# Summing softmax denominators with a one-column product, and moving the g products, in an eight-core convolution and attention kernel

### What is the reference?

```python
g_x = _proj(x, Wg, bg).transpose(0, 2, 1)
theta_x = _proj(x, Wt, bt).transpose(0, 2, 1)
phi_x = _proj(x, Wp, bp)
f = jnp.einsum('bnd,bdm->bnm', theta_x, phi_x)
f_div_C = jax.nn.softmax(f, axis=-1)
y = jnp.einsum('bnm,bmd->bnd', f_div_C, g_x)
W_y = jnp.einsum('od,bdhw->bohw', Ww, y) + bw[None, :, None, None]
return W_y + x
```

### What was edited?

Each transpose of `turn_z` becomes a product of the same 128x128 piece of `zsum` with one column of ones, so that the 128 partial sums are added in the product; four columns of a bank hold the result. `sum_z` and `invert` (one reciprocal for two blocks) become `invert_z`, one reciprocal of 128x4 from PSUM for each block. Between the layers, the g products of chunk c now stand beside the slots of chunk c, two to seven, where before those of chunks 2 and 3 stood beside the slots of chunks 0 and 1; the wait for the last x1 moves from slot 12 to slot 16, the last projection from behind slot 11 to behind slot 13. The low parts of chunks 6 and 7 are made by GpSimd from a copy that ScalarE writes from PSUM, in place of VectorE.

```diff
+def plain_part(nc, act, both, c):
+    if c == CHUNKS - 1:
+        act.wait_ge(both.low_ready, c)
+    nc.scalar.activation(both.zeros[:].rearrange("p a b -> p (a b)"), both.ps[:, both.proj_bank(c), :],
+                         ACT.Identity, bias=both.const["bias"][:, 0:1]).then_inc(both.plain_ready, 1)
+
+def low_part_late(nc, pool, both, c):
+    cols = slice(c * CH, (c + 1) * CH)
+    pool.wait_ge(both.plain_ready, c - CHUNKS + 3)
+    pool.wait_ge(both.low_ready, c)
+    nc.gpsimd.tensor_tensor(both.low[:, cols], both.zeros[:].rearrange("p a b -> p (a b)"),
+                            both.high[:, cols].bitcast(F32), ALU.subtract).then_inc(both.low_ready, 1)
...
                     finish_x1(6)
                     high_part(nc, act, both, 6)
+                    plain_part(nc, act, both, 6)
                     finish_x1(7)
...
-        rz = sb("rz", [P, 4, PER_CORE])
-        zq = sb("zq", [P, 2, 4, PER_CORE])
+        rz = sb("rz", [P, 2, 4, PER_CORE])
...
         @block.gpsimd
         def _(pool):
-            pool.wait_ge(x1_ready, CHUNKS)
+            low_part_late(nc, pool, both, 6)
+            low_part_late(nc, pool, both, 7)
+            pool.wait_ge(low_ready, CHUNKS)
...
                 for i in range(4):
-                    mm = nc.tensor.transpose(ps[:, ring_bank("turn", f), i * P:(i + 1) * P],
-                                             zsum[:, i * P:(i + 1) * P], ident)
+                    mm = nc.tensor.matmul(ps[:, ring_bank("turn", f), i:i + 1], zsum[:, i * P:(i + 1) * P],
+                                          ones[:, 0:1], start=True, stop=True)
                 mm.then_inc(z_turned_mm, 1)
...
-            G_AT = {0: 2, 1: 3, 3: 4, 4: 5, 5: 6, 6: 7}
+            G_AT = {c: c for c in range(2, CHUNKS)}
...
-                if n == 12:
+                if n == 16:
                     pe.wait_ge(x1_ready, CHUNKS)
-                if n == 20:
+                if n == 24:
                     pe.wait_ge(gt_ready, 2)
...
-                if n == 11:
+                if n == 13:
                     project(nc, pe, both, 7)
...
             high_part(nc, act, both, 7)
+            plain_part(nc, act, both, 7)
...
-            def sum_z(f):
-                p = pair_of(f)
-                dve.wait_ge(z_turned_mm, f + 1)
-                nc.vector.tensor_reduce(zq[:, p % 2, :, ORDER[f][0]], ps[:, ring_bank("turn", f), :].rearrange(
-                    "p (i k) -> p i k", i=4), AX_X, ALU.add).then_inc(zq_ready, 1)
-
-            def invert(p):
-                dve.wait_ge(zq_ready, max(PAIRS[p]) + 1)
-                if p >= 1:
-                    dve.wait_ge(rz_repeated, p)
-                nc.vector.reciprocal(rz[:], zq[:, p % 2]).then_inc(rz_ready, 1)
+            def invert_z(f):
+                p = pair_of(f)
+                dve.wait_ge(z_turned_mm, f + 1)
+                if p >= 2:
+                    dve.wait_ge(rz_repeated, p - 1)
+                nc.vector.reciprocal(rz[:, p % 2, :, ORDER[f][0]],
+                                     ps[:, ring_bank("turn", f), 0:4]).then_inc(rz_ready, 1)
...
-                if n in LOW_AFTER_SLOT:
-                    low_part(nc, dve, both, 6 + LOW_AFTER_SLOT.index(n))
```

More of the change, by code:

```diff
@@ L167, in __init__ @@
         self.low_ready = sem("low_ready")
+        self.plain_ready = sem("plain_ready")
         self.near_in = [sem(f"near_in{i}") for i in range(COPY_SEMS)]
@@ L842, in layer1_attention @@
         z_turned_mm = sem("z_turned_mm")
-        zq_ready = sem("zq_ready")
         out_mm = sem("out_mm")
@@ L857, in layer1_attention @@
         AFTER_COPY = 6
-        AFTER_Z, AFTER_RZ, AFTER_REPEAT, AFTER_SPREAD, AFTER_RZ_COPY, AFTER_OUT, AFTER_X1 = 12, 12, 14, 20, 20, 22, 22
+        AFTER_Z, AFTER_REPEAT, AFTER_SPREAD, AFTER_RZ_COPY, AFTER_OUT, AFTER_X1 = 12, 14, 20, 20, 22, 22
         LAST = BLOCKS - 1
@@ L868, in layer1_attention @@
         SCALE_AFTER_SLOT = 9
-        LOW_AFTER_SLOT = (3, 15)
         LEAD = 10
@@ L1042, in wait_turn_read @@
                 elif kind == "turn":
-                    pe.wait_ge(zq_ready, n + 1)
+                    pe.wait_ge(rz_ready, n + 1)
                 elif kind == "z":
@@ L1240, in repeat_reciprocals @@
             def repeat_reciprocals(p):
-                act.wait_ge(rz_ready, p + 1)
+                act.wait_ge(rz_ready, max(PAIRS[p]) + 1)
                 if p >= 1:
@@ L1245, in repeat_reciprocals @@
                 nc.scalar.copy(repeated[:].rearrange("p i (j n) -> p (i j) n", n=C),
-                               rz[:].rearrange("p i (j o) -> p (i j) o", o=1).broadcast_to([P, 4 * PER_CORE, C]))\
+                               rz[:, p % 2].rearrange("p i (j o) -> p (i j) o", o=1).broadcast_to([P, 4 * PER_CORE, C]))\
                     .then_inc(rz_repeated, 1)
@@ L1397, in _ @@
                     for f in z_after(g, t):
-                        sum_z(f)
-                    for p in pair_after(g, t, AFTER_RZ):
-                        invert(p)
+                        invert_z(f)
                     for p in pair_after(g, t, AFTER_OUT):
@@ L1411, in _ @@
             add_late_quad(6)
-            sum_z(LAST - 2)
-            invert(CHUNKS - 2)
+            invert_z(LAST - 2)
             add_late_quad(7)
@@ L1421, in _ @@
             add_last_quad(2)
-            sum_z(LAST - 1)
+            invert_z(LAST - 1)
             add_last_quad(3)
@@ L1425, in _ @@
             copy_last_denominator()
-            sum_z(LAST)
-            invert(CHUNKS - 1)
+            invert_z(LAST)
             scale(CHUNKS - 1)
```

### What did one profiled run look like?

The page is one execution under the profiler, slowest core; times in us unless marked ns, Lnnn a source line. Parts: engine busy times, 40 slices in busy tenths (PEclk is TensorE's granted clock), DMA queues, the critical chain, the costliest instruction groups (busy, mean ns, idle before and its releaser), DMA issues.

```text
span 581.6 us, 10046 instructions; the slowest of 8 cores (580.1 to 581.6 us)
## 1 busy us (share of the span) xinstructions
PE 556.0 (96%) x3844; PEld 316.4 (54%) x3844; DVE 483.3 (83%) x748; ACT 337.7 (58%) x636; POOL 399.9 (69%) x234
## 2 busy tenths in 40 slices
PE   8999999797989999999999999999999999999996
PEld 2346454565566556556555555556556655655442
DVE  2589888997899888878878888888878888887995
ACT  3331424133216768677666767767667776767792
POOL 3038787989603478989878798888889888888100
PEclk9999999998988999999999999999999999999999
DMA  8530000004384698798987979798797978879300
GB/s 192 134 86 2 1 3 2 3 13 97 81 190 91 136 190 162 156 199 165 189 171 156 193 142 199 163 191 162 154 203 142 199 164 172 180 154 192 72 19 18
DMA packets 14879, 74.72 MB, mean 128 GB/s; under 512 B 2352, under 2 KB 2352, under 8 KB 7344
## 3 DMA queue, kind: packets, MB, share of 16 engines
q0 software_dynamic: 8208, 59.77, 51.0%
q1 hardware_dynamic: 6336, 14.05, 9.9%
q10 hardware_dynamic: 288, 0.27, 0.2%
HBM read 5.93 MB, written 2.10 MB: 14 GB/s over the span
## 4 chain that ended last, share of the span: by engine, by line
PE 76%; DVE 11%; ACT 4%; POOL 4%; issue 3%; DMA 1%; SPq 0%; DVEq 0%; POOLq 0%; ACTq 0%
PE ps L1169 21%; PE ps L1086 20%; PE ps L1062 18%; PE ps L651 3%; DVE tmax L1288 3%; DVE prod L394 3%; POOL acc L591 3%; ACT prob L1269 2%; DVE av L439 2%; PE ps L1071 2%; DMA xw<-in_x 1%; PE ps L701 1%; PE ps L668 1%; PE ps L1106 1%; PE ps L1197 1%
## 5 line engine op out<-in xcount | busy, mean ns | idle before, releaser
L1288 DVE TENSOR_REDUCE tmax<-ps 128x1 f32<-128x512 f32 x512 | 313.8, 683 | 59.7 <-PE ps L1062 59.5
L1269 ACT ACTIVATE prob<-ps 128x512 f32<-128x512 f32 x512 | 265.3, 618 | 79.1 <-PE ps L1169 75.5
L1062 PE MATMUL ps<-ph,th 96*128 96x512 f32 x512 | 209.9, 412 | 1.2 <-DVE tmax L1288 0.5
L1169 PE MATMUL ps<-th,ph 100*128 100x512 f32 x480 | 198.7, 415 | 1.0 <-ACT prob L1269 0.3
L1169 PEld LDWEIGHTS ps<-th,ph 100*128 100x128 f32 x480 | 91.2, 190 | 77.3 <-issue 36.9
L1086 PE MATMUL ps<-prob,gt 128*32 128x512 f32 x1024 | 123.3, 598 | 0.1
L1062 PEld LDWEIGHTS ps<-ph,th 96*128 96x128 f32 x512 | 98.2, 192 | 25.0 <-DVE tmax L1288 7.2
L973 POOL TENSOR_TENSOR quads_late<-prob 128x2048 f32<-128x2048 f32 x14 | 64.3, 4593 | 14.1 <-ACT prob L1269 14.1
L591 POOL TENSOR_TENSOR acc<-acc,av 128x512 f32<-128x512 f32 x49 | 62.4, 1273 | 15.3 <-DVE attn_lo L418 6.5
L973 POOL TENSOR_TENSOR quads_early<-prob 128x2048 f32<-128x2048 f32 x8 | 36.6, 4571 | 32.6 <-ACT prob L1269 32.6
L1086 PEld LDWEIGHTS ps<-prob,gt 128*32 128x32 f32 x1024 | 26.9, 109 | 57.9 <-issue 33.9
(11 more groups left out here) (115 smaller groups left out, 525.9 us busy)
## 6 DMA issues: line engine op xcount, KB each, us to landing
quads_late<-prob POOLq DMA_DIRECT2D x28, 1024.0 KB, 7.8
quads_early<-prob POOLq DMA_DIRECT2D x15, 1024.0 KB, 7.8
quads_first<-prob POOLq DMA_DIRECT2D x14, 1024.0 KB, 8.6
xw<-in_x SPq DMA_DIRECT2D x16, 297.0 KB, 5.8
out_dram<-osb SPq DMA_DIRECT2D x8, 256.0 KB, 2.0
th<-kp SPq DMA_DIRECT2D x16, 64.0 KB, 2.0
ph<-kp SPq DMA_DIRECT2D x16, 64.0 KB, 2.0
th<-kp SPq DMA_DIRECT2D x2, 512.0 KB, 8.7
```

Source lines behind the costliest of these rows:

```text
L1062: nc.tensor.matmul(ps[:, ring_bank("slot", n), :], th[j][0:KR, q0:q0 + P], ph[j][0:KR, (k // 4) * CH:(k // 4 + 1) * CH], start=True, stop= ...
L1169: nc.tensor.matmul(ps[:, score_bank(n), :], ph[j][0:KR + ROWS, t * P:(t + 1) * P], th[j][0:KR + ROWS, cols], start=True, stop=True).then_i ...
L1269: nc.scalar.activation(prob[:, prob_slot(g, t), :], ps[:, score_bank(MT * g + t), :], ACT.Exp).then_inc(exp_done, 1)
L1288: nc.vector.tensor_reduce(tmax[:, m % 2, k % 4, k // 4:k // 4 + 1], ps[:, ring_bank("slot", n), :], AX_X, ALU.max).then_inc(max_free, 1)
```

### How long did it take before?

| what | value |
|---|---|
| time, median of 3 runs | 585.25 us (583.07 to 585.3) |
| the profiled execution's own time | 583.34 us |
| its span on the slowest core | 581.6 us |
| TensorE busy | 556.0 us, 96% |
| VectorE busy | 483.3 us, 83% |
| ScalarE busy | 337.7 us, 58% |
| GpSimd busy | 399.9 us, 69% |
| the chain that ended last | PE 76%, DVE 11%, ACT 4%, POOL 4% |

### What did the forecast say?

TensorE was taken to bound the steady part, VectorE the part between the layers. The terms +7.2 - 0.7 - 3.1 - 0.5 = +2.9 us, against runs from 583.07 to 585.3 us, gave about 587.5 us, range 583 to 591 us.

### What happened to the run time?

The edit hardly moved the run time (+0.26%).

| | before | after |
|---|---|---|
| time, median of 21 runs each | 585.25 us | 585.81 us |
| ratio, 95% interval | | 1.0026 (1.0016 to 1.0035) |
| span of the profiled execution | 581.6 us | 583.4 us |
| TensorE / VectorE busy | 556.0 / 483.3 us | 557.7 / 472.4 us |

By the ratio the kernel became about 1.5 us slower (0.0026 x 585), by its interval 0.9 to 2.0 us; the two medians lie 0.56 us apart. A few runs (one before, two after) were disturbed and far slower; the ratio leaves them out, the medians do not.

The account below looks back on a forecast made before the run.

Parts of the forecast that it names:

- Between the layers: Part between the layers: 1.3 us of g products, 0.66 us of low part and 1.1 us of VectorE idle time saved, -3.1 us.
- VectorE's saving: Steady part: the 0.68 us reduction per block taken from VectorE buys nothing, since TensorE sets the pace.
- The size of the turn: Each turn of the sums: four float32 products take 0.9 us, 0.45 us more than now; sixteen turns, +7.2 us.
- The term of 1.3 us: Between the layers: six g products of 0.22 us leave TensorE's stretch before the last accumulation, saving 1.3 us.
- The stretch at half clock: Steps right after the part between the layers: g products up to the last slot may keep the clock up, -0.5 us.
- The end: End of the kernel: VectorE's reduction of 0.70 us is on the chain and goes, -0.7 us.

### Why was the prediction right?

**The main cause.** The kernel got slower by about 1.5 us because each of 16 turns of the sums (the step that brings the softmax denominators to the partitions) takes TensorE 0.88 us where the transposes took 0.53 us, and TensorE is the engine that bounds the blocks. Over the 15 turns between the first product of g with the probabilities and the last turn that is 395.30 us in place of 390.01 us, +5.29 us or 15 x 0.353 us. With the sums changed alone the kernel took 589.04 us (ratio 1.008). With both parts of the change and products of one pass in place of two (in fp32r) it took 579.1 us (0.9908), with a turn of 0.44 us. The gains outside the blocks pay back most of it: the part between the layers alone gave 580.77 us (0.9937). The forecast had this mechanism and the direction; its sum was +2.9 us, about twice the measured +1.5 us.

**VectorE's saving is worth nothing in the blocks.** This was forecast and held. VectorE's busy time fell from 483.3 to 472.4 us, and with the sums changed alone the blocks still grew by 5.1 us, where TensorE's turns add 5.3 us.

**The size of the turn.** The forecast priced the new turn at 0.9 us, four times what a g product between the layers (L80) adds to a slot, and it measured 0.88 us. It then subtracted 0.45 us for the old turn, the piece in the chain of waits, and not 0.53 us, the distance from start to start. The new 0.9 us was such a distance; the chain shows the new turn as 0.79 us against 0.44 us. Two ways of reading were mixed, so the difference came out 0.45 us where 0.35 us was measured: 7.2 us over 16 turns in place of 5.6 us. That mis-sized term of 1.6 us is as large as the whole gap between the forecast +2.9 us and the measured +1.5 us; the smaller misses below partly cancel each other. A pass takes 0.11 us with 1, 2 or (in the g products of L80) 64 columns, so its columns do not set it; what the three share is the 128x128 load. The Trainium skill, page "TensorE: Matmul & The Clock Gate", section "LDWEIGHTS (loading the stationary operand)", lets a load take its columns divided by 1.2, in ns; for 128 columns that is an estimate of 107 ns. The trace agrees, with 0.88 / 8 = 0.11 us.

**Between the layers.** The forecast was -3.1 us: 1.3 us for six g products that leave TensorE's stretch before the last accumulation, 0.66 us for a low part that leaves VectorE, and 1.1 us for idle time of VectorE that is filled. Measured: -0.97 - 1.85 = -2.8 us. The last two terms hold in size: with the low parts back on VectorE, its stretch from the last x1 step to the negated maxima grew by 0.66 us, and the rest of the 1.85 us is 1.19 us. The forecast put the idle time ahead of x1. The trace before has it behind VectorE's own step of the last x1, where slot 12 waited until ScalarE had finished that x1 and TensorE had projected it: 1.10 us, [1.10 <-PE ps L1062] in VectorE's timeline.

The term of 1.3 us came out at 0.97 us for the median core, and at two sizes on single cores. On the four cores of each trace on which TensorE waits little or not for the x1 of chunk 6, the stretch from the first slot to VectorE's step of the last x1 fell from 9.69 us to 8.50 us, 1.19 us, near the forecast. On the four that wait for GpSimd's sum of that chunk it fell only from 10.74 to 10.17 us, 0.57 us, while TensorE's idle time in it grew from 0.6 to 1.45 us. Such a wait, on the slowest core after the change (TensorE's timeline, idle time in brackets):

```profile
146.13 0.73 PE L1080 MATMUL ps<-ph,th 96*128 96x512 f32 x2 [0.69 <-DVE av L457]
147.62 1.10 PE L72 MATMUL ps<-xb,consts 128*128 128x512 f32 x2 [0.76 <-ACT xb L514]
```

The chain of waits of the same core, L610 and L614 GpSimd's additions and scaling, L514 ScalarE's step on this x1:

```profile
142.59 1.28 POOL acc L610
...
144.01 1.26 POOL acc L610
...
145.36 1.27 POOL acc L614
...
146.66 0.82 ACT xb L514
```

**The stretch at half clock.** The matmuls right after the negated maxima ran at half clock before, and the forecast took g products up to the last slot to keep the clock up for some of it: -0.5 us. It was -1.1 us for the median core and next to nothing for the one that ends last (12.48 and 12.46 us). Before, every core took 12.45 to 13.05 us from the negated maxima to the first product of g with the probabilities. After, three cores took 10.84 us, the other five 11.51 to 12.59 us. Two cores of the changed kernel, by stretches: window, its length in us, busy us and instructions of PE, PEld, DVE, ACT and POOL, granted clock (1.00 is 2.4 GHz), DMA share, GB/s. First core 1:

```profile
168.00:170.00 2.00, 1.44 (x6) 0.69 (x6) 1.89 (x5) 0.44 (x1) 0.00 (x0) 1.00 0.92 188
170.00:175.00 5.00, 4.70 (x18) 3.19 (x19) 5.00 (x9) 3.83 (x9) 0.00 (x0) 1.00 1.03 210
```

and core 6, the slowest:

```profile
168.00:170.00 2.00, 1.42 (x6) 0.89 (x6) 2.00 (x5) 0.59 (x1) 0.00 (x0) 0.63 0.81 164
170.00:175.00 5.00, 5.00 (x12) 3.94 (x13) 3.94 (x7) 2.83 (x5) 0.00 (x0) 0.50 1.02 210
```

Core 6 falls to 1.2 GHz (0.50) after the pause of TensorE at the negated maxima, core 1 stays at 2.4 GHz (1.00) through the same pause. Since the time is that of the slowest core, a gain that only some cores have counts little for it. The gain comes with the new order of the g products, waits and projection: with the sums changed alone every core took 12.45 to 13.05 us, and with the low parts back on VectorE four cores still took 10.83 or 10.84 us. That the g products up to the last slot are what holds the clock up is only argued: the new order moved several things at once, no run moved them alone, and why some cores keep the clock stays open.

**The end.** The forecast was -0.7 us for VectorE's reduction and +0.45 us for the last turn: -0.25 us. Measured: 5.23 to 4.88 us, -0.35 us, since the last turn grew from 0.64 to 1.02 us in the chain, by 0.38 us and not 0.45 us, and the reciprocal is 0.03 us shorter. The reciprocal and ScalarE's repeat of it (L1263) have not become free, though the chain of waits names the output product (L1124) in their place. The timeline after the change:

```profile
576.84 1.08 PE L1124 MATMUL ps<-ysb,consts 128*64 128x512 f32 x4
577.16 0.62 ACT L1263 COPY zeros<-rz 128x512 f32<-128x512 f32 x1 [0.67 <-DVE rz L1376]
577.92 0.63 PE L1142 MATMUL ps<-consts,zeros 128*128 128x128 f32 x4
```

The transposes L1142 start at 577.92 us, as the product ends and 0.14 us after the end of the repeat (577.78 us). Before the change, with the product done by 575.72 us, 0.14 us also lay between the end of the repeat and the same transposes (576.14 to 576.28 us). So the two paths end together.

### What carries over to other kernels?

When work moves from an engine with slack to the one that bounds a stage, price it by passes: a float32 product with one column still loads its 128x128 operand twice, and here eight passes of 0.11 us replaced four transposes of 0.13 us. Take old and new cost by the same measure, best from start to start. Look at more than the slowest core: the slowest cores of two traces can differ in what they wait for, as between the layers here. Splitting a change by stage showed two parts worth keeping apart: -0.63% between the layers and +0.8% with the new sums.

### What was not expected of the hardware?

Products in fp32r were cheaper than the transposes of the same data in float32: 0.44 us for four against 0.53 us, though both load a 128x128 piece four times. And the same program at the same place kept the full clock on some cores and not on others: in the changed kernel 10.84 us against up to 12.59 us for one stretch of identical instructions, in one execution.
